# Graph attention on one core: gate transposes on VectorE, loads by partition quarter from two queues, bands of 1024 rows

### What is the reference?

```python
h = jnp.maximum(_layernorm(x, axis=-1), 0.0)
Wh = h @ W
s1 = Wh @ a1
s2 = Wh @ a2
e = jax.nn.leaky_relu(s1[:, None] + s2[None, :], negative_slope=0.2)
masked = jnp.where(adj > 0, e, NEG_INF)
attention = jax.nn.softmax(masked, axis=1)
out = x + jax.nn.elu(attention @ Wh)
```

### What does the change do?

The gates are transposed on VectorE, in 32x32 blocks of 32-bit words of four gate bytes. For this a load puts the columns of a chunk into the four quarters of the partitions: quarter g holds columns g x 256 to g x 256 + 255 of a chunk of 1024, partition x of it the rows 4x to 4x + 3 of each 128. A unit is 512 rows x 1024 columns, 2 MB as before, and is loaded by four DMAs of 32 partitions whose runs are 1 KB: quarters 0 and 1 from SP's queue, quarters 2 and 3 from ScalarE's. x and the output are loaded and stored by quarter too, x in 8 parts of four DMAs. There are 8 bands of 1024 rows; a weight instruction is 128x1024, a step has 8 products, and the accumulators take three banks each. The row term is transposed 8 at a time and its exponential read from PSUM. The first products start the accumulators, and three bf16 matmuls per band add a tiny multiple of the mean, which stands for rows without an edge. ScalarE scales the sums and takes their exponential (`take_sums`), VectorE finishes the band (`elu`), SP stores it; POOL does neither any more. The gate multiplies the weight instead of bounding it. In the general path, which the traces don't take, the same layout is followed. The core of the diff:

```diff
-CHUNK = 1024
+SQ = 32
+RUN = 256
...
+CHUNK = 4 * RUN
 STEPS = CHUNK // P
+BAND = CHUNK
+TILES = BAND // P
+UNIT = BAND // 2
...
+        def load_unit(eng, band, unit, groups):
+            chunk, half = unit // 2, unit % 2
+            slot = unit % RAW_SLOTS
+            for group in groups:
+                first = chunk * CHUNK + group * RUN
+                rows = adj_runs[half][:, :, bass.ds(band, 1), :, first:first + RUN]
+                eng.dma_start(raw[group * SQ:(group + 1) * SQ, slot, :, :].rearrange("p (b q) j -> p b q j", q=4),
+                              rows.rearrange("x b k q j -> x b (k q) j")).then_inc(raw_in[slot], 16)
...
+                    for u in range(UNITS):
+                        sp.wait_ge(gate_ready, band * UNITS + (u - RAW_SLOTS + 1))
+                        load_unit(sp, band, u, (0, 1))
+                        if u == UNITS - 6:
+                            sp.wait_ge(out_ready, band)
+                            store_band(sp, band - 1, range(4), out_done)
...
         def _(act):
-
-            act.sem_inc(sums_copied, 2)
+            for k in range(CHUNKS):
+                for group in (2, 3):
+                    load_x(act, k, group)
+            for u in range(RAW_SLOTS):
+                load_unit(act, 0, u, (2, 3))
...
+                def load_ahead(band, u, last):
+
+                    ahead = u + RAW_SLOTS - 1
+                    if ahead >= UNITS and last:
+                        return
+                    act.wait_ge(gate_ready, band * UNITS + u)
+                    load_unit(act, band + ahead // UNITS, ahead % UNITS, (2, 3))
...
+                    for t in range(TILES):
+                        rows, columns = slice(t * F, (t + 1) * F), acc[half][:, t // BANK_TILES, t % BANK_TILES, 0:F]
+                        scale = rden[:, half, t // BANK_TILES, t % BANK_TILES:t % BANK_TILES + 1]
+                        nc.scalar.activation(hbuf[:, rows], columns, ACT.Copy, scale=scale)
+                        ins = nc.scalar.activation(ebuf[:, rows], columns, ACT.Exp, scale=scale)
+                    ins.then_inc(sums_taken, 1)
+
+                def band_of_gates(band, half, first=False, last=False):
+                    for u in range(first, UNITS):
+                        form_gates(band, u)
+                        load_ahead(band, u, last)
+                        if u == 7 and not first:
+                            take_sums(band - 1, 1 - half)
+                        if u == 13 and not last:
+                            exp_rows(band + 1, 1 - half)
...
+                        dve.wait_ge(weights_used, band * BAND_STEPS + (jt + 1))
+                        nc.vector.scalar_tensor_tensor(
+                            weights[:, u % WT_SLOTS, :], rbc[:, half, :], beta[:, bass.ds(jt, 1)],
+                            turned_bytes[:, chunk, v // QUAD, :, v % QUAD], ALU.max, ALU.mult)\
+                            .then_inc(weights_ready, 1)
+                        if v in (3, 6) and not (last and chunk == 1):
+
+                            ahead = 2 * chunk + 1 + v // 3
+                            dve.wait_ge(gate_ready, band * UNITS + pair * 4 + (ahead + 1))
+                            words = gate[:, ahead % GATE_SLOTS, :, :].bitcast(I32)\
+                                .rearrange("p k (w y) -> p w k y", w=WB)
+                            to = slice((v // 3 - 1) * UNIT, v // 3 * UNIT)
+                            nc.vector.transpose(turned[:, 1 - chunk, :, to], words).then_inc(turned_ready, 1)
...
+                    chained(1, nc.vector.tensor_scalar(ebuf, ebuf, 1.0, -1.0, ALU.min, ALU.add))
+                    chained(2, nc.vector.tensor_tensor(ebuf, ebuf, hbuf, ALU.max))
...
+                for u in range(2):
+                    turn_gates(0, u)
+                band_of_weights(0, 0, first=True)
...
-                    for q in range(QUADS):
-                        for r in range(ROWS):
...
-                                ins = nc.tensor.transpose(
-                                    turned[(k * QUADS + q) % TURNED_SLOTS][:, c, r * P:(r + 1) * P],
-                                    words[:, c, :], identb[:, :])
-                    ins.then_inc(turned_ready, 1)
...
+                    for t in range(TILES):
+                        ins = nc.tensor.matmul(acc[half][:, t // BANK_TILES, t % BANK_TILES, 0:FD],
+                                               weights[:, u % WT_SLOTS, t * P:(t + 1) * P], moving,
+                                               start=start and t % BANK_TILES == 0, stop=stop, skip_group_check=True)
                     ins.then_inc(weights_used, 1)
```

More of the change, by code:

```diff
@@ new lines, in graph_attention @@
+        g_hp = weights[:, 2, UNIT:UNIT + F]
+        g_n = weights[:, 3, UNIT:UNIT + F]
+        g_o = [obuf[:, k * F:(k + 1) * F] for k in range(2)]
+        x_runs = x.rearrange("(k a w y b) f -> a k y w (b f)", a=4, w=WB, y=SQ, b=QUAD)
+        out_runs = out.rearrange("(k a w y b) f -> a y k w (b f)", a=4, w=WB, y=SQ, b=QUAD)
+        adj_runs = adj.rearrange("(k q w x b) j -> w x b k q j", q=4, w=WB, x=SQ, b=QUAD)
+        adj_tiles = adj.rearrange("(k a w y b) j -> a w b y k j", a=4, w=WB, y=SQ, b=QUAD)
@@ L173, in safe, with store_band @@
+        def store_band(eng, band, groups, signal):
+            for group in groups:
+                part = slice(group * SQ, (group + 1) * SQ)
+                rows = out_runs[group][:, bass.ds(band, 1), :, :].rearrange("y k w c -> y (k w) c")
+                eng.dma_start(rows, obuf[part, :].rearrange("p (w c) -> p w c", w=WB)).then_inc(signal, 16)
         def safe(eng):
@@ new lines, in take_sums @@
+                def take_sums(band, half):
+                    act.wait_ge(rden_ready, band + 1)
+                    if not isinstance(band, int) or band >= 1:
+                        act.wait_ge(out_ready, band)
+                    for t in range(TILES):
+                        rows, columns = slice(t * F, (t + 1) * F), acc[half][:, t // BANK_TILES, t % BANK_TILES, 0:F]
[3 more added lines that the diff above has]
+                    ins.then_inc(sums_taken, 1)
@@ L809, in multiply @@
-                def multiply(band, pair, u, half, last):
-                    pe.wait_ge(weights_ready, band * BAND_STEPS + pair * PAIR + (u + 1))
-                    if u % STEPS == 0:
-                        pe.wait_ge(w_rest, pair * 2 + (u // STEPS + 1))
-                    for r in range(ROWS):
-                        ins = nc.tensor.matmul(acc[half][:, r // 2, (r % 2) * FD:(r % 2 + 1) * FD],
-                                               weights[:, u % WT_SLOTS, r * P:(r + 1) * P],
-                                               wh[:, bass.ds(pair * PAIR + u, 1), 0:FD].rearrange("p t f -> p (t f)"),
-                                               start=False, stop=last and r % 2 == 1, skip_group_check=True)
-                    ins.then_inc(weights_used, 1)
@@ new lines, in chunk_of_products, with add_mean @@
+                def chunk_of_products(band, chunk, half, start=False, stop=False):
+                    pe.wait_ge(w_rest, chunk + 1)
+                    for u in range(STEPS):
+                        multiply(band, chunk, u, half, start and u == 0, stop and u == STEPS - 1)
+                def add_mean(half):
+                    pe.wait_ge(mean_rows_ready, 2 * BANK_TILES)
+                    for b in range(3):
+                        nc.tensor.matmul(acc[half][:, b, :, :].rearrange("p t f -> p (t f)"), tiny[:, :],
+                                         mean_rows[:, :, :].rearrange("p t f -> p (t f)"), start=False, stop=False,
+                                         skip_group_check=True)
@@ new lines, in band_of_products @@
+                def band_of_products(band, half, last=False, wait=True):
+                    if wait:
+                        pe.wait_ge(sums_taken, band - 1)
+                    chunk_of_products(band, 0, half, start=True)
+                    with pe.Fori(1, TURN_CHUNK) as chunk:
+                        chunk_of_products(band, chunk, half)
+                    if not last:
+                        pe.wait_ge(r_ready, band + 1)
+                        turn_z(band + 1)
+                    with pe.Fori(TURN_CHUNK, CHUNKS - 1) as chunk:
+                        chunk_of_products(band, chunk, half)
+                    add_mean(half)
+                    chunk_of_products(band, CHUNKS - 1, half, stop=True)
@@ L846, in safe_path @@
                 pe.wait_ge(w_first, 2)
-                with pe.Fori(0, BANDS // 2 - 1) as pair:
+                for half in range(2):
+                    band_of_products(half, half, wait=False)
+                with pe.Fori(1, BANDS // 2 - 1) as pair:
                     for half in range(2):
```

577 lines of the change are left out of this document (274 added, 303 removed).

### What did one profiled run look like?

The page is one execution under the profiler, slowest core; times in us unless marked ns, Lnnn a source line. Parts: engine busy times, 40 slices in busy tenths (PEclk is TensorE's granted clock), DMA queues, the critical chain, the costliest instruction groups (busy, mean ns, idle before and its releaser), DMA issues.

```text
span 1107.6 us, 27993 instructions
## 1 busy us (share of the span) xinstructions
PE 1077.9 (97%) x10533; PEld 1072.1 (97%) x10533; DVE 814.1 (73%) x1249; ACT 510.1 (46%) x234; POOL 186.1 (17%) x168
## 2 busy tenths in 40 slices
PE   4799999999999999999999999999999999999997
PEld 4699999999999999999999999999999999999997
DVE  7677777777777777777777777777777777777776
ACT  3845435354453544544445444544454353544440
POOL 4340020110302012030200303020030202103030
PEclk9899999999999999999999999999999999999999
DMA  9596776776676767767677676676767767666700
GB/s 331 198 350 230 272 275 253 262 277 234 234 300 249 288 232 270 267 227 300 240 273 266 240 280 247 264 276 240 272 230 282 273 247 269 270 238 232 299 9 14
DMA packets 71499, 277.24 MB, mean 250 GB/s; under 512 B 2672, under 2 KB 2800, under 8 KB 71472
## 3 DMA queue, kind: packets, MB, share of 16 engines
q1 hardware_dynamic: 70272, 272.97, 64.9%
q0 software_dynamic: 1200, 3.93, 0.9%
HBM read 272.70 MB, written 4.19 MB: 250 GB/s over the span
## 4 chain that ended last, share of the span: by engine, by line
PE 94%; DVE 3%; issue 1%; DMA 0%; POOL 0%; POOLq 0%; ACT 0%; SPq 0%; DVEq 0%
PE ps L814 83%; PE ps L804 10%; DVE stats L490 1%; DVE weights L524 1%; PE ps L785 1%; PE ps L762 0%; PE ps L755 0%; DMA xs<-in_x 0%; PE ps L823 0%; DVE mean L507 0%; POOL wh L341 0%; DVE tmp L509 0%; DVE mean L505 0%; DVE weights L647 0%; DVE weights L642 0%
## 5 line engine op out<-in xcount | busy, mean ns | idle before, releaser
L623 DVE SCALAR_TENSOR_TENSOR weights<-rbc,beta,ps 128x512 f32<-128x512 f32 x1024 | 760.7, 747 | 271.0 <-PE ps L814 162.7
L814 PE MATMUL ps<-wh,weights 128*128 (+1 forms) x8192 | 949.8, 276 | 1.2 <-DVE weights L623 0.9
L814 PEld LDWEIGHTS ps<-wh,weights 128*128 128x128 f32 x8192 | 929.2, 192 | 2.1 <-issue 1.9
L407 ACT ACTIVATE gate<-raw 128x4096 uint8<-128x4096 int32 x127 | 459.0, 3615 | 442.5 <-PE ps L804 442.5
L804 PE MATMUL ps<-identb,gate 128*128 128x128 bf16 x2048 | 136.0, 220 | 1.8 <-DVE mean_wh L593 1.8
L293 POOL TENSOR_TENSOR neg<-empty,mean_wh 128x512 f32<-128x512 f32 x15 | 15.5, 1031 | 703.3 <-DVE rden L606 703.3
L804 PEld LDWEIGHTS ps<-identb,gate 128*128 128x128 bf16 x2048 | 125.9, 98 | 3.8 <-DVE mean_wh L593 2.2
L422 ACT ACTIVATE rbc<-rbc 128x512 f32<-128x512 f32 x16 | 10.1, 630 | 103.3 <-DVE rbc L572 103.3
L305 POOL TENSOR_TENSOR obuf<-obuf,neg 128x512 f32<-128x512 f32 x15 | 19.2, 1278 | 136.3 <-ACT neg L417 136.3
L300 POOL TENSOR_SCALAR hp<-hp 128x512 f32<-128x512 f32 x15 | 28.9, 1925 | 0.0
L755 PE MATMUL ps<-identf,weights 128*128 128x128 f32 x64 | 11.2, 302 | 13.5 <-POOL weights L262 9.5
(11 more groups left out here) (68 smaller groups left out, 151.6 us busy)
## 6 DMA issues: line engine op xcount, KB each, us to landing
raw<-in_adj SPq DMA_DIRECT2D x128, 2048.0 KB, 7.7
out_x<-obuf POOLq DMA_DIRECT2D x15, 256.0 KB, 2.4
xs<-in_x SPq DMA_DIRECT2D x1, 2048.0 KB, 12.9
xs<-in_x SPq DMA_DIRECT2D x2, 512.0 KB, 4.1
xs<-in_x SPq DMA_DIRECT2D x1, 1024.0 KB, 7.5
out_x<-weights SPq DMA_DIRECT2D x1, 256.0 KB, 2.2
wext<-in_L_gnn_W SPq DMA_DIRECT2D x1, 64.0 KB, 1.9
a<-in_L_gnn_a SPq DMA_DIRECT2D x2, 0.5 KB, 2.0
```

Source lines behind the costliest of these rows:

```text
L407: nc.scalar.activation(gate[:, k % GATE_SLOTS, :, :], raw[:, k % RAW_SLOTS, :, :], ACT.Sign).then_inc(gate_ready, 1)
L623: nc.vector.scalar_tensor_tensor(weights[:, u % WT_SLOTS, :], rbc[:, half, :], beta[:, bass.ds(jt, 1)], turned_bytes[u // QUAD % TURNED_SL ...
L814: ins = nc.tensor.matmul(acc[half][:, r // 2, (r % 2) * FD:(r % 2 + 1) * FD], weights[:, u % WT_SLOTS, r * P:(r + 1) * P], wh[:, bass.ds(p ...
```

### How fast was the old version?

| | us |
|---|---|
| median of 3 runs | 1108.8 (1108.24 to 1108.91) |
| span of the profiled execution | 1107.6 |
| TensorE busy in it | 1077.9 |
| VectorE busy | 814.1 |
| ScalarE busy | 510.1 |
| POOL busy | 186.1 |

### What did the forecast say?

TensorE, busy 97% of the 1107.6 us span, was taken as the bound. 1107.6 - 113 + 17 + 5 + 4 + 2 = 1022.6; with 1.2, given as 1023 us, range 1003 to 1260.

### What happened to the run time?

The edit saved 6.5% of the run time.

The changed kernel takes **1036.5 us** (median of 4 runs, 1035.9 to 1037.1), the kernel before 1108.9 in the same comparison: a ratio of **0.935, 95% interval 0.934 to 0.936**. The forecast was 1023 us, range 1003 to 1260. The profiled execution took 1036.3 us, its span is 1034.6.

A forecast was written before the change was run, and what follows sets the result against it.

The forecast's parts named there:

- the likeliest case: Whole kernel: TensorE sets the pace, 1023 us, own range 1003 to 1045; chance 0.58.
- Transposes leave TensorE, minus 113: TensorE between chunks: 127 groups of gate transposes at 0.89 us go, minus 113 us.
- VectorE, nothing: VectorE per chunk: weights and transposes at 1.2 us each take 12.0 of 14.4 us, covered by TensorE, no cost.
- ScalarE's gates, nothing: ScalarE per unit: a 3.62 us gate and two DMA issues make 4.7 of 7.2 us, no cost.
- Packets of 1 KB: Adjacency loads: 42.4 ns a packet, 386 GB/s, 5.4 us per unit of 7.2, hidden with the thinnest cover.
- Blocked queue, plus 17: Start: a full queue holds ScalarE's load issues, first activation at 27 instead of 10.3 us, plus 17 us.
- First chunk, plus 5: Before the first product: row transposes, wider exponential, gate, transpose and weight instruction follow one another, plus 5 us.
- the end, plus 2: From last product to end of span: scalings, finishing instructions and store issues take 9.5 instead of 7.8 us, plus 2.
- Stores on SP, plus 4: Band ends: SP's store wait delays its half of unit 11; 0.6 us for each of 7 bands, plus 4, ends 0 and 20.
- the engines three quarters busy: Sign of being right, in the loads: packets under 1.3 times 42 ns and DMA engines three quarters busy.
- first rival: Adjacency loads: the two queues take turns at 205 GB/s, a unit takes 10.2 us, 1380 us in all; chance 0.14.
- the 0.14 and the 0.11: Slower chances in the loads: queues taking turns 0.14; 1 KB packets or partly disturbing queues, 257 to 205 GB/s, 0.11.

The follow-up runs named there:

- the doubled transposes: Changed kernel with SP's store wait behind the band's last load, plus every VectorE transpose after the first two done twice into a spare buffer: 1036.4 us.
- the late store: Changed kernel with only SP's wait for the finished band moved from behind unit 10 to behind the band's last load, unit 15: 1027.3 us.
- the run that freed ScalarE: Changed kernel with ScalarE issuing only its half of x and unit 0 before its first activation, SP all of units 1 to 3: 1019.5 us.
- three edits: Changed kernel with store wait behind the band's last load, ScalarE's early issues cut to unit 0, and POOL's Wh scaling on VectorE: 1003.8 us, ratio 0.905.

### Why was the prediction nearly right, point by point?

The mechanism was right, the likeliest case is the one that came, and the time lies 13.5 us above it. By the forecast's own steps:

- *Transposes leave TensorE, minus 113*: right in kind, too small by nearly 7. 512 products in 57.18 us leave no gap. The 7.20 us of the earlier trace rows were read as 64 products at 112.5 ns; at 111.7, which holds in both kernels, 8192 take 6.6 us less, and this belonged to the transposes: 127 groups at 0.94 to 0.95 are 120 us.
- *VectorE, nothing*: right. 1.24 and 1.29 us for 1.2 and 1.2; the doubled transposes show both the cover and its end, where the forecast had it ("with a transpose twice as dear, just even").
- *ScalarE's gates, nothing*: right; without the store's trouble its gates wait for transposes alone.
- *Packets of 1 KB*: hidden, as forecast, but for the catching up behind a store, and dearer. 346 GB/s over sixteen engines are 47.4 ns a packet, not 42.4. With the late store the stream runs at 290 of these 346.
- *Blocked queue, plus 17*: right. The first activation came at 28.83 instead of 27, 18.5 us behind the kernel before, and taking the issues away gave 16.8. The Trainium skill (DMA: Bandwidth & Descriptors, "Issuing engines are not separate DMA queues") says that the time to initiate a DMA is usually small against the DMA itself. By that the sum would have been 13 us lower; the 18.64 us row and the run that freed ScalarE decide against it here.
- *First chunk, plus 5*, and *the end, plus 2*: right; first product 74.1 for 74 (57.3 without the early issues, 5.4 behind the kernel before), end 9.4 us for 9.5.
- *Stores on SP, plus 4*: **the term that was mis-sized**. Its chain came nearly as written: SP's half issued 7.8 us after the turn that began at 246.05 (forecast 7.5), landed 7.7 later (7), gated 3.6 after. The next transpose began at 265.21, 19.2 us after that turn for a forecast of 18, so 4.8 us late and not 3.6. The failing step is the last one, "VectorE's lead of three to four weight slots (about 5 us) pays for most of this; I put 0.6 us": the lead paid 3.1, the gaps were 1.7 us each, 11.7 together, and the run without them gained 8.9.
- *Missing: POOL and VectorE.* The forecast moved the gates from PSUM to SBUF and took POOL's scaling as staying where it was; it didn't ask what the new place of an input does beside POOL. 3.4 us.
- *Missing: TensorE's loop.* 5.3 us of gap and some 2.8 at the lower clock; the forecast has no term for it, and TensorE shows no such gap in the kernel before.

1022.6 - 6.6 + 7.7 (stores) + 3.5 (POOL) + 8.1 (loop) gives 1035.3, against a span of 1034.6. The minus 6.6 is luck: without that misreading the forecast would have missed by 19 us. (The forecast's 1022.6 with the 1.2 us is 1023.8, not 1023; and the 1045 us that it gives for 291 GB/s is not by the formula of its first rival, which gives 989 there.)

Of the forecast's signs, those of being right came, the first activation 1.8 us late, but for the engines three quarters busy, which the DMA share can't show. Two signs of being wrong came as well: gates waited for landings in 66 of 127 units, and products stood behind VectorE's weights 12 times. The place of the store made most of both: without it no gate waits for a landing, and five of the 12 waits are left, all at the start.

The rivals: that the two queues take turns did not happen, and the reason given against it (each alone needs less than 205 GB/s) holds: one queue has 214 GB/s, two in different halves 346. The Trainium skill (SBUF — State Buffer, "Can I just issue two DMAs to hit both halves?") has two such transfers serialize, at 6% over one. Here two queues that keep to different halves move 62% more than one (346 against 214), and 8% more (232) when both move through the same halves; the measurement decides. Had the diff given the queues quarters 0 and 2 and 1 and 3, the kernel would have been slower than before: the 0.14 and the 0.11 that stood on this were chances worth keeping.

### What carries over to other kernels?

A queue that both loads and stores must not wait for a result while loads stand behind it: put the store behind the last load that the wait does not need, and look in the DMA rate by slices for a dip that returns. When loads go to part of the partitions from two queues, give each queue its own half, as here, and let it keep to it. And when an input moves from PSUM to SBUF, ask which POOL work runs beside its reader. Look, too, at TensorE's products where an outer loop goes back to its head.

### What did the runs show of the hardware that was not expected?

- One queue that loads quarter after quarter moves 214 GB/s; two queues in different halves 346, two in the same half 220 to 230. The DMA share is 1.1 in all three.
- A queue's issue can hold a compute engine for long: eight issues took ScalarE 18.64 us, two only 1.27 to 1.4 in the middle of the run or where the queue was not full.
- Going back to the head of TensorE's loop over bands took 5.3 us in the changed kernel and 6.2 to 6.3 in the runs with the late store and with three edits, and the granted clock behind it was 0.50. A 16 KB piece of program came in the midst of each of these gaps; the kernel before loads no such piece from 165 to 970 us and has no gap.
- A VectorE instruction with both inputs in SBUF went from 1.28 to 2.3 us beside POOL's, and POOL's from 1.89 to 2.67.
